# Experts' matmuls with the two fp32 treatments exchanged: gate and up plain, down projection in three rounded passes

### What does this kernel compute?

```python
logits = xn @ gate_w.T                                  # 64 experts
scores = softmax(logits); topk_w, topk_ids = top_k(scores, 6)
gu = einsum('th,efh->tef', xn, w_gate_up)               # 256 -> 2 * 176
g, u = gu[..., :176], gu[..., 176:]
act = silu(g) * u * comb[:, :, None]                    # comb: the token's weight for the expert
routed = einsum('tef,ehf->th', act, w_down)             # 176 -> 256
...
out = x + retention(xn) + routed + shared
```

### What was edited?

Gate and up of the experts become two plain fp32 matmuls that read the weights from the ring and the transposed rows without a split. The down projection becomes six rounded matmuls: rounded by rounded, rest of the activation by rounded weights, rounded activation by rest of the weights. ScalarE rounds the down weights one iteration ahead into four buffers, and VectorE makes their rest into three; VectorE's rest of the activation is made at the start of the next iteration, in place of the rest of the rows. The tile for further tokens behind the loop is changed in the same way.

```diff
@@ -134,9 +134,9 @@
         with nc.sbuf_tensor("early_w", [P, 3 * NG * H], f32) as early_w:
             wq_sb = view(early_w, 0, NG, H)
             wkv_sb = view(early_w, NG * H, NG, 2 * H)
-        xT_both = sb("xT_both", [P, 4, H])
-        xT, xT_lo = xT_both[:, 0:2, :], xT_both[:, 2:4, :]
-        aT = sb("aT", [P, 2, 2 * P])
+        xT = sb("xT", [P, 2, H])
+        aT_both = sb("aT_both", [P, 4, 2 * P])
+        aT, aT_lo = aT_both[:, 0:2, :], aT_both[:, 2:4, :]
         bq_sb = sb("bq_sb", [P, NG])
         bkv_sb = sb("bkv_sb", [P, 2 * H])
         sdn_sb = sb("sdn_sb", [P, 3, H])
...
@@ -203,9 +203,9 @@
         w2_sb = sb("w2_ring", [P, RING, W2C])[0:F1]
         sg = sb("sg", [P, 2, F])
         act = sb("act", [P, 2, 2 * F1])
-        w_split = slab("w_split", 6 * 4 * F)
-        w_hi = view(w_split, 0, 4, 4 * F)
-        w_lo = view(w_split, 4 * 4 * F, 2, 4 * F)
+        w_split = slab("w_split", 7 * W2C)
+        w_hi = view(w_split, 0, 4, W2C)[0:F1]
+        w_lo = view(w_split, 4 * W2C, 3, W2C)[0:F1]
         kv = sb("kv", [P, NC, 2 * H])
 
 
...
@@ -504,14 +504,14 @@
             def split_w(t):
                 act_e.wait_ge(w_in[t % RING], w_loaded(t))
                 if t >= 4:
-                    act_e.wait_ge(gu_ps, t - 3)
-                nc.scalar.copy(rr(w_hi[:, t % 4, :]), w1_sb[:, t % RING, :]).then_inc(whi_sb, 1)
+                    act_e.wait_ge(y_ps, t - 3)
+                nc.scalar.copy(rr(w_hi[:, t % 4, :]), w2_sb[:, t % RING, :]).then_inc(whi_sb, 1)
 
             def evac_xT(t):
                 act_e.wait_ge(xT_ps, t + 1)
                 if t >= 2:
                     act_e.wait_ge(gu_ps, t - 1)
-                nc.scalar.copy(rr(xT[:, t % 2, :]), XT[:, 0:H]).then_inc(xT_sb, 1)
+                nc.scalar.copy(xT[:, t % 2, :], XT[:, 0:H]).then_inc(xT_sb, 1)
 
             def silu(t):
                 act_e.wait_ge(gu_ps, t + 1)
...
@@ -523,7 +523,7 @@
                 act_e.wait_ge(aT_ps, t + 1)
                 if t >= 2:
                     act_e.wait_ge(y_ps, t - 1)
-                nc.scalar.copy(aT[0:F1, t % 2, :], AT[0:F1, 0:2 * P]).then_inc(aT_sb, 1)
+                nc.scalar.copy(rr(aT[0:F1, t % 2, :]), AT[0:F1, 0:2 * P]).then_inc(aT_sb, 1)
 
             def evac_y(t):
                 act_e.wait_ge(y_ps, t + 1)
...
@@ -547,16 +547,14 @@
             for c in range(BIAS_POOL):
                 act_e.wait_ge(kv_ps, c + 1)
                 nc.scalar.copy(kv[:, c, :], ps[c % 4][:]).then_inc(kv_sb, 1)
+            evac_xT(0)
             split_w(0)
-            split_w(1)
-            evac_xT(0)
-            split_w(2)
             silu(0)
             evac_xT(1)
 
             for t in range(TILES):
-                if t + 3 < TILES:
-                    split_w(t + 3)
+                if t + 1 < TILES:
+                    split_w(t + 1)
                 piece, c = PLAN.get(t - 1, (None, 0))
                 if piece == "keys":
                     evac_keys(c)
...
@@ -706,15 +704,15 @@
 
             def w_low(t):
                 dve.wait_ge(whi_sb, t + 1)
-                if t >= 2:
-                    dve.wait_ge(gu_ps, t - 1)
-                V.tensor_tensor(rr(w_lo[:, t % 2, :]), w1_sb[:, t % RING, :], w_hi[:, t % 4, :],
+                if t >= 3:
+                    dve.wait_ge(y_ps, t - 2)
+                V.tensor_tensor(rr(w_lo[:, t % 3, :]), w2_sb[:, t % RING, :], w_hi[:, t % 4, :],
                                 ALU.subtract).then_inc(wlo_sb, 1)
 
-            def x_low(t):
-                dve.wait_ge(xT_sb, t + 1)
-                V.tensor_tensor(rr(xT_lo[:, t % 2, :]), XT[:, 0:H], xT[:, t % 2, :], ALU.subtract)\
-                    .then_inc(xlo_sb, 1)
+            def a_low(t):
+                dve.wait_ge(aT_sb, t + 1)
+                V.tensor_tensor(rr(aT_lo[0:F1, t % 2, :]), AT[0:F1, 0:2 * P], aT[0:F1, t % 2, :], ALU.subtract)\
+                    .then_inc(alo_sb, 1)
 
             def gate_up(t, comb):
                 dve.wait_ge(sg_sb, t + 1)
...
@@ -827,17 +825,16 @@
                     dve.wait_ge(summed_dve, dve_sums.index(c) + 1)
                 V.tensor_tensor(x_sb[:, c, :], shared_out(c)[:, 0:H], x_sb[:, c, :], ALU.add).then_inc(res_sb, 1)
 
+            dve.wait_ge(act_zero, 1)
             w_low(0)
-            x_low(0)
-            dve.wait_ge(act_zero, 1)
-            w_low(1)
             gate_up(0, of_expert(0, H))
-            x_low(1)
             scatter_index(0, of_expert(0, H + E))
 
             for t in range(TILES):
-                if t + 2 < TILES:
-                    w_low(t + 2)
+                if t >= 1:
+                    a_low(t - 1)
+                if t + 1 < TILES:
+                    w_low(t + 1)
                 piece, c = PLAN.get(t - 1, (None, 0))
                 if piece == "scaling":
                     scale_chunk(c)
...
@@ -853,8 +850,6 @@
                     dve.wait_ge(rows_in[(t + 1) % AHEAD], 16 * ((t + 1) // AHEAD + 1))
                     extra_weight((t + 1) % AHEAD, t + 1 - E, link)
                     gate_up(t + 1, ov_s[:, 4:5])
-                if t + 2 < TILES:
-                    x_low(t + 2)
                 if t + 1 < E:
                     scatter_index(t + 1, of_expert(t + 1, H + E))
                 elif t + 1 < TILES:
...
@@ -865,6 +860,8 @@
                     dve.wait_ge(ov_list_ps, 1)
                     indices(HEAD[0][:, 0:1], ov_t[:, 0:1], gidx[:, E:E + 1]).then_inc(extra_ready, 1)
 
+            a_low(TILES - 1)
+
             n_ov = dve.value_load(ov_n[0:1, 0:1], min_val=0, max_val=E - 1)
 
             def ov_body(j):
...
@@ -1025,17 +1022,11 @@
                     ins = nc.tensor.transpose(XT[:, h * P:(h + 1) * P], rows[:, r, h * P:(h + 1) * P], ident)
                 ins.then_inc(xT_ps, 1)
 
-            def gate_up(bank, t, xb, hb, lb):
-                pe.wait_ge(whi_sb, t + 1)
+            def gate_up(bank, t, xb, slot):
                 pe.wait_ge(xT_sb, t + 1)
-                for n, (a, b, ready) in enumerate(((xT[:, xb, :], w_hi[:, hb, :], None),
-                                                   (xT_lo[:, xb, :], w_hi[:, hb, :], xlo_sb),
-                                                   (xT[:, xb, :], w_lo[:, lb, :], wlo_sb))):
-                    if ready is not None:
-                        pe.wait_ge(ready, t + 1)
-                    for h in range(NG):
-                        ins = mm(bank[:, 0:2 * F], rr(a[:, h * P:(h + 1) * P]), rr(b[:, h * 2 * F:(h + 1) * 2 * F]),
-                                 start=(n == 0 and h == 0), stop=(n == 2 and h == NG - 1))
+                for h in range(NG):
+                    ins = mm(bank[:, 0:2 * F], xT[:, xb, h * P:(h + 1) * P], w1_sb[:, slot, h * 2 * F:(h + 1) * 2 * F],
+                             start=(h == 0), stop=(h == NG - 1))
                 ins.then_inc(gu_ps, 1)
 
             def trans_act(t, b):
...
@@ -1050,11 +1041,18 @@
                              start=(c == 0), stop=(c == NC - 1))
                 ins.then_inc(ov_list_ps, 1)
 
-            def down(t, b, slot):
+            def down(t, b, hb, lb):
                 pe.wait_ge(aT_sb, t + 1)
-                mm(Y[:, 0:H], aT[0:F1, b, 0:P], w2_sb[0:F1, slot, 0:H], start=True, stop=False)
-                mm(Y[:, 0:H], aT[0:F2, b, P:2 * P], w2_sb[0:F2, slot, H:2 * H],
-                   start=False, stop=True).then_inc(y_ps, 1)
+                pe.wait_ge(whi_sb, t + 1)
+                for n, (x_, w_, ready) in enumerate(((aT[:, b, :], w_hi[:, hb, :], None),
+                                                     (aT_lo[:, b, :], w_hi[:, hb, :], alo_sb),
+                                                     (aT[:, b, :], w_lo[:, lb, :], wlo_sb))):
+                    if ready is not None:
+                        pe.wait_ge(ready, t + 1)
+                    for h, f in enumerate((F1, F2)):
+                        ins = mm(Y[:, 0:H], rr(x_[0:f, h * P:(h + 1) * P]), rr(w_[0:f, h * H:(h + 1) * H]),
+                                 start=(n == 0 and h == 0), stop=(n == 2 and h == 1))
+                ins.then_inc(y_ps, 1)
 
             def shared_half(m, o, done):
                 n, f = m // 3, m % 3
...
@@ -1129,22 +1127,22 @@
                 pe.wait_ge(w_in[t % RING], w_loaded(t))
                 if t >= 1:
                     pe.wait_ge(act_sb, t)
-                gate_up(GU, t, t % 2, t % 4, t % 2)
+                gate_up(GU, t, t % 2, t % RING)
 
             def tile_trans_x(t):
                 if t >= 1:
-                    pe.wait_ge(xlo_sb, t)
+                    pe.wait_ge(xT_sb, t)
                 trans_x(t, rows_in[t % AHEAD], 16 * (t // AHEAD + 1), t % AHEAD)
 
             def tile_trans_act(t):
                 if t >= 1:
-                    pe.wait_ge(aT_sb, t)
+                    pe.wait_ge(alo_sb, t)
                 trans_act(t, t % 2)
 
             def tile_down(t):
                 if t >= 1:
                     pe.wait_ge(y_sb, t)
-                down(t, t % 2, t % RING)
```

(21 more changed lines are left out.)

### What does the profiler show before the change?

How to read it: one execution, slowest core, us unless ns; L and a number is a source line. 1 busy time by engine, 2 the same in 40 slices (tenths; PEclk the granted TensorE clock), 3 DMA queues, 4 the chain that set the end, 5 groups by cost and what they waited for, 6 DMA issues and landing times.

```text
span 277.0 us, 5490 instructions
## 1 busy us (share of the span) xinstructions
PE 252.4 (91%) x1562; PEld 210.2 (76%) x1562; DVE 191.1 (69%) x493; ACT 146.1 (53%) x389; POOL 175.4 (63%) x160
## 2 busy tenths in 40 slices
PE   8987785499999999999999999999999999998685
PEld 6753573388889899899899899899998996445444
DVE  4767966379877686867766867876867572039955
ACT  1378600157766757666766767657577663310000
POOL 1195557787777877877777877778777724206600
PEclk9999979669999999999999999999999999999989
DMA  6898420499899999999999889999999721079712
GB/s 217 299 323 251 135 77 12 118 313 297 280 285 261 292 281 298 273 300 271 275 286 266 289 278 278 302 294 288 284 293 269 242 94 45 16 263 414 270 38 77
DMA packets 29410, 65.38 MB, mean 236 GB/s; under 512 B 5958, under 2 KB 9088, under 8 KB 29380
## 3 DMA queue, kind: packets, MB, share of 16 engines
q1 hardware_dynamic: 21684, 47.70, 54.5%
q0 software_dynamic: 7696, 17.33, 21.0%
HBM read 59.42 MB, written 11.14 MB: 255 GB/s over the span
## 4 chain that ended last, share of the span: by engine, by line
PE 71%; DVE 5%; issue 4%; DMA 4%; ACT 1%; POOL 0%; DVEq 0%; POOLq 0%; SPq 0%; ACTq 0%
PE ps L1037 24%; PE ps L1055 10%; PE ps L1056 10%; PE ps L1044 6%; PE ps L1025 5%; PE ps L1123 5%; PE ps L1064 4%; PE ps L1079 3%; PE ps L1109 2%; DVE w_ring L911 2%; DMA w_ring<-parts 2%; DMA digits<-table,gidx 1%; DVE w_ring L910 1%; PE ps L1092 1%; PE ps L1119 1%
## 5 line engine op out<-in xcount | busy, mean ns | idle before, releaser
L417 POOL DMA_INDIRECT parts<-tab_slab,sidx x65 | 72.7, 1119 | 32.8 <-ACT tab_slab L532 14.8
L1037 PE MATMUL ps<-w_split,xT_both 128*128 128x352 f32 x390 | 81.5, 346 | 1.8 <-ACT xT_both L514 1.1
L408 POOL DMA_INDIRECT digits<-table,gidx x65 | 68.6, 1055 | 20.0 <-issue 18.4
L1037 PEld LDWEIGHTS ps<-w_split,xT_both 128*128 128x128 f32 x390 | 63.6, 195 | 3.7 <-issue 3.2
L711 DVE TENSOR_TENSOR w_split<-w_ring,w_split 128x704 fp32r<-128x704 f32 x65 | 57.7, 888 | 0.1
L723 DVE SCALAR_TENSOR_TENSOR act<-ps,digits,sg 128x176 f32<-128x176 f32 x64 | 25.6, 401 | 45.9 <-ACT sg L520 44.9
L508 ACT CAST w_split<-w_ring 128x704 fp32r<-128x704 f32 x65 | 50.8, 783 | 0.0
L532 ACT COPY tab_slab<-ps 128x256 f32<-128x256 f32 x65 | 24.2, 372 | 32.9 <-PE ps L1056 32.9
L1055 PE MATMUL ps<-w_ring,aT 96*128 96x256 f32 x130 | 38.9, 380 | 0.5 <-ACT aT L526 0.5
L1056 PE MATMUL ps<-w_ring,aT 80*128 80x256 f32 x130 | 38.8, 379 | 0.0
L526 ACT COPY aT<-ps 96x256 f32<-96x256 f32 x65 | 24.0, 370 | 25.7 <-PE ps L1044 25.4
(11 more groups left out here) (153 smaller groups left out, 324.0 us busy)
## 6 DMA issues: line engine op xcount, KB each, us to landing
w_ring<-in_w SPq DMA_DIRECT2D x65, 352.0 KB, 3.9
w_ring<-in_w SPq DMA_DIRECT2D x65, 192.0 KB, 5.3
w_ring<-parts SPq DMA_DIRECT2D x8, 768.0 KB, 6.5
digits<-table,gidx POOLq DMA_INDIRECT x65, 5.5
parts<-tab_slab,sidx POOLq DMA_INDIRECT x65, 5.5
x_sb<-in_x SPq DMA_DIRECT2D x4, 256.0 KB, 3.1
table<-tab_slab POOLq DMA_DIRECT2D x1, 1024.0 KB, 10.8
out<-x_sb SPq DMA_DIRECT2D x8, 128.0 KB, 1.7
```

What stands on the lines that cost most here:

```text
L408: pool.indirect_dma_start(out=rows[:, r, :], out_offset=None, in_=table, in_offset=bass.IndirectOffsetOnAxis(ap=gidx[:, t:t + 1], axis=0), ...
L417: pool.indirect_dma_start(out=parts, out_offset=bass.IndirectOffsetOnAxis(ap=sidx[:, t:t + 1], axis=0), in_=y[:, b, :], in_offset=None, bo ...
L1037: ins = mm(bank[:, 0:2 * F], rr(a[:, h * P:(h + 1) * P]), rr(b[:, h * 2 * F:(h + 1) * 2 * F]), start=(n == 0 and h == 0), stop=(n == 2 and ...
```

### What were the times without the change?

| | before |
|---|---|
| time, median of 3 runs | 280.14 us (279.3 to 280.4) |
| profiled execution | 278.81 us, its span 277.0 us |
| mean granted TensorE clock | 0.969 |
| TensorE matmul busy | 252.4 us, 91% |
| VectorE busy | 191.1 us, 69% |
| ScalarE busy | 146.1 us, 53% |
| GpSimd busy | 175.4 us, 63% |
| mean DMA rate | 236 GB/s |

### What was predicted before the run?

The prediction took TensorE, busy 30.00 of 30 us in the expert stage, as the bound, each of 65 tiles paying its matmuls. Sum: 280.1 + 5 (matmuls) + 0.5 (new wait) = 285.6 us; range 282.8 to 292.

### What happened to the run time?

Run time went up by 6.3%.

The kernel takes 297.47 us (median; 296.67 to 297.91), the kernel before 279.72 us beside it: the ratio is 1.063, 95% interval 1.0594 to 1.0664. It is slower by 17.8 us, three times the forecast, and above the range.

What follows compares the result with a forecast made beforehand.

Steps and rivals of the forecast that it cites:

- TensorE's costs: Expert stage, each tile: plain gate and up 0.21 us more, six rounded down-projection matmuls 0.13 us less than before.
- a line through those of 352 and 512 columns: Rounded matmuls: 0.42 ns per column plus 0.015 us, from 0.162 and 0.229 us each, so 0.122 us for 256 columns.
- The net of +0.08 us per tile: Expert stage: dearer plain gate and up less the cheaper rounded down projection, on TensorE in every tile.
- The forecast of +5 us: Expert stage: 0.08 us more TensorE matmul time per tile, over 65 tiles.
- The few tenths: Start of the expert stage: a few tenths of a us gained, since no split stands ahead of the first matmul.
- The weight loads: Rounded down projection: a load of 0.10 us should just hide behind a matmul of 0.122 us.
- The rival in which a rounded load is too long for a short matmul: Down projection: each rounded matmul still takes 0.162 us, the tile loses 0.32 us, time near 300 us; no separate chance given.
- The new link: Activations' low part, between their transpose and the down projection: covered by 1.18 us of gate and up, 0.5 us allowed.
- VectorE idle for a quarter of the stage: Expert stage: VectorE works about 22 of each 30 us, so it was taken as off the path.
- its smaller splits: ScalarE and VectorE split 96 x 512 values rather than 128 x 704; claimed to free nothing.

### Why was the prediction wrong?

The change took gate and up of each expert from three rounded passes to plain fp32 and the down projection from plain fp32 to three rounded passes. The forecast was 285.6 us, slower by 5.5 us; the kernel measured 297.47 us against 279.72 us, slower by 17.8 us.

**The main cause** is the order of work in VectorE's in-order queue. The change puts the rest of the activation (what rounding leaves of it) at the head of VectorE's iteration, where it waits for the transposed activation, and with it wait all steps behind it: the rest of the weights (0.69 us), the attention piece (the mask of the scores is 1.41 us) and then the product that makes the tile's activation. The next gate and up writes the PSUM bank that this product reads, and the code makes TensorE wait for it: ahead of 13 tiles it is idle for 11.0 us in all, and each of these gaps ends 0.10 us behind the end of the product. Eight tiles with a mask went from 2.28 to 3.54 us. With the attention pieces alone moved behind the product, and not one matmul changed, the kernel measured 281.44 us, ratio 1.010 (1.0064 to 1.0138) instead of 1.063 (1.0594 to 1.0664): 5.3 hundredths of 279 us, or nearly 15 of the 17.8 us, were this wait; some 0.6 us of them are a gap in an early tile that the kernel before has too. With the rest of the weights alone moved ahead of the rest of the activation the gap fell from 1.04 to 0.26 us and the time to 287.45 us.

**TensorE's costs: right for a tile, too high in sum.** The prediction set 1.18 us for plain gate and up, from 0.43 us per 256 columns; measured 1.19. It set 0.73 us for six rounded matmuls of 256 columns, from a line through those of 352 and 512 columns; measured 0.71. The net of +0.08 us per tile was +0.06. The kernel with the pieces moved shows what this half of the change costs by itself: the expert stage is 3.3 us longer (180.33 against 177.01), the kernel 2.6 us. The forecast of +5 us was about twice that: it took 65 times 0.08, where most tiles pay 0.06; the first two, at a granted clock of 0.50, pay 0.6 us each, and two other early tiles take 0.4 and 0.7 us less. The few tenths that the prediction hoped to gain at the start of the stage do not show: the first gate and up starts at 52.84 us before and between 52.21 and 53.77 us in the five kernels with the change.

**The weight loads: right.** The rival in which a rounded load is too long for a short matmul, and six of them take 0.97 us, would have made it about 300 us. That the measured time lies near that is chance: the six took 0.71 us.

**The new link: the step that failed.** The prediction asked whether the rest of the activation is ready when the down projection wants it, found 1.18 us of gate and up in between, and allowed 0.5 us. That answer holds for the down projection: in the changed kernel TensorE waits ahead of it once, for 0.5 us, as it did before. It did not ask who stands behind that step in VectorE's queue, and so priced at 0.5 us what cost nearly 15. VectorE's waits show it: before, 45.9 us of idle time directly ahead of the product; after, 57.7 us ahead of the rest of the activation and 14.5 us ahead of the product.

The Trainium skill, page "TensorE: Matmul & The Clock Gate", section "Architectural detail: the array is 16× 32×32, not 1× 128×128", says that VectorE's queue is strictly first in, first out. The trace agrees: VectorE sat idle for 1.52 us until 167.19 us ahead of the rest of the activation, although the scores for the mask behind it had been there since 166.41 us.

**"VectorE idle for a quarter of the stage": the wrong reading.** The prediction took VectorE's busy time, about 22 us of each 30, as a sign that VectorE is off the path, so that its smaller splits free nothing; where the new steps stand in its queue it did not ask. After the change VectorE was less busy still, 18.4 us of 30, and became the engine that TensorE waited for. The share of busy time tells how much room there is, not where in the iteration it lies.

**The other side of the trade.** With gate and up plain and the down projection plain, with no rests at all on VectorE, the kernel measured 290.1 us and had no gap in any tile behind the first three, with the pieces ahead of the product. So neither the plain matmuls nor the mask alone makes the gap; it takes the rests ahead of them.

**How narrow the room is.** With both moves of order in one kernel, the attention pieces behind the product and the rest of the weights ahead of the rest of the activation, the time was 286.91 us, 5.5 us more than with the pieces alone moved: mask and rest of the weights then stood ahead of the rest of the activation, and the down projection waited for it in its middle in eight tiles.

### What carries over to other kernels?

When a change moves a step to another place of an in-order queue, price it twice: is its result ready in time, and what stands behind it while it waits? Put a step that waits for a late input behind those whose inputs are there, unless a bottleneck engine needs it first, and place long optional pieces directly behind the result that the bottleneck waits for. Idle time ahead of the right instruction is slack; the same time ahead of another is a delay.

### What did the runs show of the hardware?

A gap that the profile calls "issue" can be a plain wait for another engine. TensorE's 11.0 us of it in the changed kernel, 13 times, was gone when only VectorE's order was changed. Each of the 13 ended 0.10 us behind the end of VectorE's product (170.04 and 170.14 us in one of them), and so did the eight of 0.26 us that were left when the rest of the weights alone was moved (164.43 and 164.53 us).

The Trainium skill, page "Perfetto Trace Analysis", section "Per-instruction lifecycle: what the profiler-reported window actually captures", says that the wait for a semaphore lies outside the window that a profile reports for an instruction. The trace agrees: the 1.04 us ahead of the matmul belonged to no instruction.

A group of plain matmuls behind such a gap takes 1.42 us on the chain, one without a gap 1.19 us, so a wait costs 0.23 us more than its length. The starts of the single matmuls divide it. Without a gap the first matmul of gate and up starts 0.16 us before the modelled end of the transpose ahead of it; behind a gap this overlap is lost. The other 0.07 us lie in the first matmul: the second starts 0.37 us behind it rather than 0.30. Its weight load starts 0.03 us ahead of it there, rather than 0.11 us; that fits a load which has no other matmul to hide behind, but no run tested it.

The exchange of plain for rounded costs more at the low clock. Gate and up in the first two tiles, at a granted clock of 0.50 (1.2 GHz), took 1.90 us in three rounded passes and 2.48 us plain, 0.58 us more; at the full clock it was 0.97 and 1.19 us on the chain.
